# A dynamic convolution and a wavelet mixing layer: the second mixing product is issued a group later, its output gets two pairs of banks, and the first statistics loads are issued sooner

## Chip, cores and metric

The kernel runs on 1 core of a Trainium2 chip. The metric is the device time of one execution in microseconds. The engines are named as in the profile: PE (TensorE matmuls; PEld are its weight loads), DVE (VectorE), ACT (ScalarE), POOL (GpSimd) and SP (SyncE, which here only issues DMAs).

## What is computed

The input is 16 images of 64 channels with 112 x 112 pixels. Two residual layers follow each other, each on a group-normalised input:

```python
# layer 0: dynamic convolution, four expert kernels weighted per image
x = x + L0(gn(x))     # conv 3x3 with 4*64 outputs, out = einsum("bkohw,bk->bohw", conv, softmax(att))
# layer 1: one level of a dual-tree wavelet transform, a block-diagonal complex MLP on the bands, inverse
yl, yh = dtcwt_fwd(gn(x))          # row and column filters, four bands per direction
r1 = relu(xr @ w1[0] - xi @ w1[1] + b1[0]); i1 = relu(xr @ w1[1] + xi @ w1[0] + b1[1])
r2 = r1 @ w2[0] - i1 @ w2[1] + b2[0];       i2 = r1 @ w2[1] + i1 @ w2[0] + b2[1]
x = x + dtcwt_inv(yl, (r2, i2))
```

## The kernel before

Every engine has a program of its own, written by hand, and they meet in counting semaphores (`S["name"]`). An outer loop goes over the 16 images (`b`). Values are kept as a sum of two float16 parts, hi and lo: ACT casts to hi, DVE or POOL subtracts for lo, and PE multiplies the parts.

One image has these stages:

1. **Convolution.** 14 banks of 8 image rows (`conv_bank`, L382 and L388). PE alternates between two banks of PSUM, so bank kk waits for `x1_sum` of bank kk-2, which DVE gives after its two reads of that bank (`conv`: L979 to L983). Between two banks DVE also measures half a chunk of the next image (`measure`, L852, bn_stats on the tile `xc`). `xc` has two slots; `measure` waits until the chunk has come (`xc_in`).
2. **Columns** of the wavelet transform (`column_step`, L401 to L405, copies in L705 and L829).
3. **Mixing** (`mixing`), twice, for 32 channels each (`p` = 0 and 1, unit `u`). The 112 columns are cut into NG = 14 groups. Per group g: PE filters rows into Z (`row_step`, L421 to L426); ACT and DVE copy it out (`z_hi` L712, `z_lo` L993); PE does the first product (`mix1`, L440); ACT applies bias and ReLU into the tile `rt` (`r_full`, two instructions, L720); DVE casts `rt` (`r_hi`, L1000) and POOL subtracts (`r_lo`, L1208); PE does the second product (`mix2`, L454 and L461); ACT and DVE copy that out to Y (`y_hi` L728 and L730, `y_lo` two subtractions in L829). `rt` has one buffer: `r_full` of g waits for `r_lo` of g-1. R, which holds the hi and lo of `rt`, has two slots. The output Y of `mix2` lies in PSUM banks 4 and 7, for the last group in 5 and 6, so that `mix2` of g waits for `y_hi` and `y_lo` of g-1. Beside this, in p = 0, POOL copies a tile TL in steps 2 to 5 (`low_copy`, L1227), and every fourth step DVE, ACT and POOL make a part of the tile RP (`rp_full` in L829 with output `lt`, `rp_hi` L735, `rp_lo` L1218).
4. **Inverse** (`inverse`), after each mixing, with the stores of the output (L298) and the DMAs that lay the next image out for the convolution (`stack_rows` L276, `stack_pairs` L284).

In a mixing step the orders are: PE `row_step(g)`, `mix1(g-1)`, `mix2(g-2)`; ACT `z_hi(g)`, `r_full(g-1)`, `y_hi(g-2)`; DVE `z_lo(g)`, `r_hi(g-1)`, `y_lo(g-2)`; POOL `r_lo(g-1)`. Steps 2 to 5 are written out; steps 6 to 13 are a hardware loop of four steps on ACT, DVE and POOL (`pairs`, L239), whose branch has line 242. PE's steps are all written out.

SP issues all DMAs in one queue. At the end of an image its order is: stacks of the last chunk, the last store, the loop's branch, then the loads of chunks 0 and 1 of the next image's statistics (`measure_loads`, L262), which wait for `chunk_lo`, a count that the stack of the same chunk has waited for before.

## Time and profile before

| | us |
|---|---|
| median of 3 timed runs | 3830.45 (3824.07 to 3834.17) |
| the profiled execution | 3844.03 |
| its span, first to last instruction | 3842.2 |
| PE busy | 3447.6 (90%) |
| DVE, ACT, POOL busy | 2638.3 (69%), 2057.7 (54%), 1578.0 (41%) |

The rows below are of the profiled execution, with times from the start of its span. A timeline row gives start, duration, engine, line, operation, output<-input, shape, how many instructions were merged, and in brackets the idle time ahead of it on its engine and what ended that idle time.

### The profile page before, as it was taken

To read this page: it belongs to the slowest core of one execution; us is meant where nothing else is said; L and a number is where in the kernel's file an instruction comes from. 1 tells how busy PE (TensorE), PEld (TensorE's weight loads), DVE (VectorE), ACT (ScalarE), POOL (GpSimd) and SP (SyncE) were. 2 spreads that over 40 slices of the span, in tenths; PEclk is the share of its full clock that TensorE was granted. 3 is DMA by queue.
4 is the path that set the end of the run, shared out by engine and by line. 5 is a ranking of instruction groups with operands and counts; after the bars stand their busy time and mean duration, and the time that the engine had idled before them with its cause. 6 is when DMAs were issued, how large, how long until landed. Compare 5 with 4: busy or idle time off the path is not lost.

```text
span 3842.2 us, 145916 instructions
## 1 busy us (share of the span) xinstructions
PE 3447.6 (90%) x59253; PEld 3041.3 (79%) x59253; DVE 2638.3 (69%) x4421; ACT 2057.7 (54%) x3740; POOL 1578.0 (41%) x1420
## 2 busy tenths in 40 slices
PE   2899998989989899989999989999898988989988
PEld 2788787878878788777887778878787787878877
DVE  4776767767677676766757677676775767767676
ACT  1563645646365463655636556464664636646365
POOL 2543534344343443435425354353433434444343
PEclk8999999999999999999999999999999999999999
DMA  5133230322314123131332313323032230422314
GB/s 128 31 79 87 67 79 23 96 68 67 89 30 98 50 68 98 46 87 35 77 89 55 82 31 78 88 67 79 24 93 71 68 84 21 100 61 67 93 33 94
DMA packets 330290, 266.90 MB, mean 69 GB/s; under 512 B 266016, under 2 KB 297648, under 8 KB 329648
## 3 DMA queue, kind: packets, MB, share of 16 engines
q1 hardware_dynamic: 329648, 257.69, 27.6%
q8 instruction: 482, 7.90, 0.9%
q14 instruction: 160, 1.31, 0.1%
HBM read 122.62 MB, written 51.38 MB: 45 GB/s over the span
## 4 chain that ended last, share of the span: by engine, by line
issue 32%; PE 27%; POOL 21%; SPq 10%; DVE 4%; ACT 3%; DMA 2%; POOLq 1%; DVEq 0%; ACTq 0%
POOL R L1208 12%; PE PS L382 10%; PE PS L388 6%; POOL TL L1227 4%; SPq L284 4%; POOL RP L1218 3%; PE PS L497 3%; SPq L276 3%; PE PS L520 2%; DMA xc<-in_x 1%; PE PS L492 1%; SPq L298 1%; PE PS L483 1%; SPq L258 1%; ACT zr L720 1%
## 5 line engine op out<-in xcount | busy, mean ns | idle before, releaser
L1208 POOL TENSOR_TENSOR R<-zr,R 128x672 f16<-128x672 f32 x416 | 607.9, 1461 | 654.9 <-DVE R L1000 654.9
L829 DVE TENSOR_TENSOR Y<-PS,Y 128x256 f32 (+3 forms) x896 | 457.2, 552 | 203.4 <-ACT Y L728 202.2
L382 PE MATMUL PS<-w,xs 128*128 128x192 f16 (+2 forms) x6750 | 502.2, 234 | 99.4 <-DVE bank_sum L982 80.4
L382 PEld LDWEIGHTS PS<-w,xs 128*128 128x128 f16 x6750 | 483.0, 100 | 106.5 <-DVE bank_sum L982 85.0
L720 ACT ACTIVATE zr<-PS,b1s 128x448 f32<-128x448 f32 (+1 forms) x896 | 436.7, 540 | 205.6 <-POOL R L1208 175.5
L1212 POOL TENSOR_TENSOR xring<-xc,xring 128x896 f16<-128x896 f32 x112 | 205.7, 1837 | 828.1 <-ACT xring L751 828.1
L440 PE MATMUL PS<-zr,m1w 64*128 64x336 f16 x5376 | 464.6, 304 | 19.7 <-ACT zr L720 17.8
L993 DVE SCALAR_TENSOR_TENSOR zr<-PS,scol,zr 128x672 f16<-128x672 f32 x448 | 407.5, 913 | 98.2 <-ACT zr L712 94.3
L695 ACT CAST x<-PS 112x512 f32 (+1 forms) x224 | 131.3, 586 | 641.2 <-PE PS L388 641.2
L454 PEld LDWEIGHTS PS<-m2w,R 128*64 128x64 f16 x10752 | 224.0, 112 | 292.8 <-issue 201.5
L742 ACT CAST I<-PS 112x896 f16<-112x896 f32 x256 | 231.9, 906 | 381.4 <-PE PS L497 381.3
L829 DVE TENSOR_TENSOR I<-PS,I 112x896 f16<-112x896 f32 x256 | 279.1, 1090 | 218.7 <-ACT I L742 218.4
L497 PE MATMUL PS<-k_ihh,Y 128*128 128x112 f16 x6144 | 418.1, 213 | 0.0
L454 PE MATMUL PS<-m2w,R 128*64 128x64 f16 x10752 | 278.8, 197 | 153.8 <-DVE Y L829 77.5
L712 ACT ACTIVATE zr<-PS,scol 128x672 f16<-128x672 f32 x448 | 369.0, 825 | 65.3 <-PE PS L424 65.3
L1198 POOL TENSOR_TENSOR Y<-Y 112x512 f32<-112x512 f32 x208 | 264.1, 1270 | 318.2 <-ACT Y L701 314.3
L728 ACT CAST Y<-PS 128x512 f32 (+1 forms) x448 | 262.6, 586 | 219.8 <-PE PS L461 208.3
L461 PE MATMUL PS<-m2w,R 128*128 128x128 f16 x5376 | 378.0, 220 | 0.0
L421 PE MATMUL PS<-k_rowf,T 112*128 112x112 f16 x1792 | 352.1, 214 | 28.5 <-ACT T L705 10.0
L424 PE MATMUL PS<-k_rowf,T 112*128 112x224 f16 x1792 | 376.8, 259 | 0.0
L829 DVE TENSOR_TENSOR x<-PS,x 112x512 f32 (+1 forms) x224 | 154.3, 689 | 297.7 <-ACT Y L701 280.5
L440 PEld LDWEIGHTS PS<-zr,m1w 64*128 64x128 f16 x5376 | 229.3, 94 | 160.7 <-issue 23.5
(133 smaller groups left out, 7905.2 us busy)
## 6 DMA issues: line engine op xcount, KB each, us to landing
xc<-in_x SPq DMA_DIRECT2D x448, 224.0 KB, 3.6
xs<-xring SPq DMA_DIRECT2D x476, 114.0 KB, 3.3
out<-O SPq DMA_DIRECT2D x256, 196.0 KB, 2.6
xp<-xring SPq DMA_DIRECT2D x476, 57.0 KB, 2.5
zr<-in_cw SPq DMA_DIRECT2D x17, 864.0 KB, 4.4
Y<-in_x SPq DMA_DIRECT2D x14, 224.0 KB, 5.8
cw_last<-in_cw SPq DMA_DIRECT2D x1, 288.0 KB, 3.0
xc<-in_m1raw SPq DMA_DIRECT2D x1, 256.0 KB, 2.8
```

The lines of the kernel that those rows point to most:

```text
L382: mm(PS[:, 6 + slot, lo * C:(hi + 1) * C], xsw[:, bass.ds((kk * ROWS + row) * WP + dx, LW)], w16[:, w0:w0 + (hi - lo + 1) * C], start=(row ...
L421: mm(o[:, 0:112], low, f[:, 112:224], start=(part == 0), stop=False, skip_group_check=True)
L424: i = mm(o[:, 112:336], high, f[:, 0:224], start=False, stop=(part == 1), skip_group_check=True)
L440: i = mm(PS[:, 2 + jj, 0:JG * RW], m1w[r, p, hp, wpart, :], mv, start=(n == 0), stop=(n == 5))
L454: mm(o1[64 * hp:64 * hp + 64], R[:, slot, dpart, jj, 0:64], m2w[:, p, wpart, 64 * hp:64 * hp + 64], start=(jj == 0 and dpart + wpart == 0) ...
L461: i = mm(o2, R[:, slot, dpart, jj, 64:192], m2w[:, p, wpart, :], start=(jj == 0 and dpart + wpart == 0), stop=(jj == 2 * JG - 1 and dpart ...
L497: i = mm(hi, Y2w[:, bass.ds(((dpart * 2 + hp) * PC + ch) * W, LW)], k["ihh"][:, f * 224 + hp * 112:f * 224 + hp * 112 + 112], start=False, ...
L712: nc.scalar.activation(Z[:, slot, 0, :, :], PS[:, banks:banks + JG, 0:ZW], ACT.Copy, scale=scol[:, p:p + 1]).then_inc(S["z_hi"], 1)
L720: ins = nc.scalar.activation(rt[:, :, :, :].rearrange("p (j q) b i -> p q j (b i)", j=JG)[:, :, :, c0:c1], PS[:, 2:4, 0:JG * RW].rearrange ...
L829: return v.tensor_tensor(o, a, b_, op)
L993: v.scalar_tensor_tensor(Z[:, slot, 1, :, :], PS[:, banks:banks + JG, 0:ZW], scol[:, p:p + 1], Z[:, slot, 0, :, :], ALU.mult, ALU.subtract ...
L1208: v.tensor_tensor(bands(slot, 1), rt[:, :, :, :], bands(slot, 0), ALU.subtract).then_inc(S["r_lo"], 1)
```

## The change

- `mix2` of group g-3 stands in step g, between `row_step(g)` and `mix1(g-1)`. `y_hi` and `y_lo` of g-3 likewise stand ahead of `r_full(g-1)` and `r_hi(g-1)`. In the end of a mixing `rows_low(u, 1)` stands ahead of the last `mix2`.
- From group 3 on Y alternates between banks (5, 6) and (4, 7), and `mix2` waits for the copies of the group two before.
- Chunks 0 and 1 of the statistics are loaded by `first_loads_of`, ahead of the last store of the image before, and for image 1 ahead of the 16 small DMAs of the bias rows.
- All inner hardware loops (`pairs`) on ACT, DVE and POOL are written out; the loop over images stays.

```diff
-        Y_BANKS, Y_LAST = (4, 7), (5, 6)
+        Y_BANKS, Y_FIRST = ((4, 7), (5, 6)), 3
+        def y_banks(g):
+
+            return Y_BANKS[g % 2 if g >= Y_FIRST else 0]
...
-        def pairs(eng, first, last, body, unroll=2, skip=0):
-
-
-            with eng.Fori(skip, (last - first) // unroll) as t:
+        def pairs(first, last, body, unroll=2, skip=0):
+
+
+            for t in range(skip, (last - first) // unroll):
                 for o in range(unroll):
                     body(t * unroll + (first + o), o, t)
...
+            def first_loads_of(n, nn):
+
+                for q in range(2):
+                    sp.wait_ge(S["chunk_lo"], nn * NCH - 1 + q)
+                    sp.nop(nofuse=True)
+                    load_chunk(n, q)
+
             def measure_loads(n, nn):
 
-                for q in range(NCH + 2):
-                    if q >= 2:
-                        sp.wait_ge(S["bst_done"], nn * 2 * NCH + 2 * (q - 1))
-                    else:
-                        sp.wait_ge(S["chunk_lo"], nn * NCH - 1 + q)
+                for q in range(2, NCH + 2):
+                    sp.wait_ge(S["bst_done"], nn * 2 * NCH + 2 * (q - 1))
+                    sp.nop(nofuse=True)
                     load_chunk(n, q)
...
+                    if p == 1 and e == NE - 1:
+                        first_loads_of(later, nn + 1)
                     store(e)
...
+            first_loads_of(1, 1)
             sp.wait_ge(S["bias_lo"], 1)
...
+            def mix2(u, p, g, slot):
+
+                banks = y_banks(g)
                 pe.wait_ge(S["r_hi"], u * NG + g + 1)
-                if reuse:
-                    pe.wait_ge(S["y_hi"], u * NG + g)
-                    pe.wait_ge(S["y_lo"], u * NG + g)
+                if g != 0 and g != Y_FIRST:
+                    used = g - 1 if g < Y_FIRST else g - 2
+                    pe.wait_ge(S["y_hi"], u * NG + used + 1)
+                    pe.wait_ge(S["y_lo"], u * NG + used + 1)
...
                 mix1(u, p, 1, 1, True)
                 early()
-                mix2(u, p, 0, 0, False)
-                row_step(u, 3, 3)
-                mix1(u, p, 2, 0, True)
-                mix2(u, p, 1, 1, True)
-                between()
-
-                def step(g, o, t):
+                for g in range(3, NG):
                     row_step(u, g, g)
-                    mix1(u, p, g - 1, (o + 1) % 2, True)
-                    mix2(u, p, g - 2, o, True)
-                straight(4, NG, step)
-                mix1(u, p, NG - 1, 1, True)
-
+                    if g - 3 == Y_FIRST:
+                        small_read()
+                    mix2(u, p, g - 3, (g - 3) % 2)
+                    if g - 3 == 1:
+                        between()
+                    mix1(u, p, g - 1, (g - 1) % 2, True)
+                mix2(u, p, NG - 3, (NG - 3) % 2)
+                mix1(u, p, NG - 1, (NG - 1) % 2, True)
+
+                pe.wait_ge(S["z_lo"], (u + 1) * NG)
                 pe.wait_ge(S["rp_hi"], (u + 1) * NR)
                 pe.wait_ge(S["rp_lo"], (u + 1) * NR)
                 pe.wait_ge(S["tl_done"], (u + 1) * NTL)
                 rows_low(u, 0)
-                mix2(u, p, NG - 2, 0, True)
-                mix2(u, p, NG - 1, 1, False, Y_LAST)
+                mix2(u, p, NG - 2, (NG - 2) % 2)
+                pe.wait_ge(S["r_full"], (u + 1) * NG)
                 rows_low(u, 1)
+                mix2(u, p, NG - 1, (NG - 1) % 2)
...
-                def step(g, o, t, first=False):
-                    z_hi(u, p, g, o % 2)
+                for g in range(2, NG):
+                    z_hi(u, p, g, g % 2)
+                    if g >= 3:
+                        y_hi(u, g - 3, y_banks(g - 3))
                     r_full(u, p, g - 1)
-                    y_hi(u, g - 2)
-                    if first:
+                    if g == 2:
                         rp_hi(u, 0)
-                    if o == 2:
-                        rp_hi(u, t + 1)
-                for o in range(4):
-                    step(2 + o, o, 0, o == 0)
-                pairs(act, 2, NG, step, unroll=4, skip=1)
+                    if g % 4 == 0:
+                        rp_hi(u, g // 4)
+                y_hi(u, NG - 3, y_banks(NG - 3))
                 r_full(u, p, NG - 1)
-                y_hi(u, NG - 2)
-                y_hi(u, NG - 1, Y_LAST)
+                y_hi(u, NG - 2, y_banks(NG - 2))
+                y_hi(u, NG - 1, y_banks(NG - 1))
...
-                def step(g, o, t, reuse=True):
-                    z_lo(u, p, g, o % 2)
-                    if not reuse:
+                for g in range(2, NG):
+                    z_lo(u, p, g, g % 2)
+                    if g == 2:
                         scales[1]()
                         rp_full(u, p, 0, False)
-                    r_hi(u, g - 1, (o + 1) % 2, reuse)
-                    y_lo(u, g - 2)
-                    if o == 1:
-                        rp_full(u, p, t + 1)
-                for o in range(4):
-                    step(2 + o, o, 0, o > 0)
-                between()
-                pairs(dve, 2, NG, step, unroll=4, skip=1)
-                r_hi(u, NG - 1, 1)
+                    if g >= 3:
+                        y_lo(u, g - 3, y_banks(g - 3))
+                    r_hi(u, g - 1, (g - 1) % 2, g > 2)
+                    if g % 4 == 3 and g // 4 + 1 < NR:
+                        rp_full(u, p, g // 4 + 1)
+                    if g - 3 == 1:
+                        between()
+                y_lo(u, NG - 3, y_banks(NG - 3))
+                r_hi(u, NG - 1, (NG - 1) % 2)
                 dve.wait_ge(S["r_hi"], (u + 1) * NG)
                 tt(bands(1, 1), rt[:, :, :, :], bands(1, 0), ALU.subtract).then_inc(S["r_lo"], 1)
-                y_lo(u, NG - 2)
-                y_lo(u, NG - 1, Y_LAST)
+                y_lo(u, NG - 2, y_banks(NG - 2))
+                y_lo(u, NG - 1, y_banks(NG - 1))
```

PE, one step of a mixing (the tiles: T gives Z, `zr` is Z in SBUF, `R` the rectified values). Before:

```order
L424 MATMUL PS<-k_rowf,T 128x224
L440 MATMUL PS<-zr,m1w 128x336 [waits r_full,z_hi]
L440 MATMUL PS<-zr,m1w 128x336 x7
L440 MATMUL PS<-zr,m1w 128x336 [waits z_lo]
L440 MATMUL PS<-zr,m1w 128x336 x3
L454 MATMUL PS<-m2w,R 64x32x2 [waits y_lo,y_hi,r_hi]
L454 MATMUL PS<-m2w,R 64x32x2 x15
L454 MATMUL PS<-m2w,R 64x32x2 [waits r_lo]
L454 MATMUL PS<-m2w,R 64x32x2 x7
L461 MATMUL PS<-m2w,R 128x64x2 x12
```

PE, the same place now:

```order
L437 MATMUL PS<-k_rowf,T 128x224
L469 MATMUL PS<-m2w,R 64x32x2 [waits y_lo,y_hi,r_hi]
L469 MATMUL PS<-m2w,R 64x32x2 x15
L469 MATMUL PS<-m2w,R 64x32x2 [waits r_lo]
L469 MATMUL PS<-m2w,R 64x32x2 x7
L476 MATMUL PS<-m2w,R 128x64x2 x12
L453 MATMUL PS<-zr,m1w 128x336 [waits r_full,z_hi]
L453 MATMUL PS<-zr,m1w 128x336 x7
L453 MATMUL PS<-zr,m1w 128x336 [waits z_lo]
L453 MATMUL PS<-zr,m1w 128x336 x3
```

The second product has moved ahead of the first, and it is that of one group earlier.

DVE, one step out of the hardware loop of a mixing (`zr` is Z or, as input of the cast, `rt`). Before:

```order
L993 SCALAR_TENSOR_TENSOR zr<-PS,scol,zr 128x672 [waits z_hi]
L999 REGISTER_ALU [waits r_full]
L1000 CAST R<-zr 128x12x56 [waits m2_done]
L829 ISA [waits y2_hi]
L829 TENSOR_TENSOR Y<-PS,Y 128x64x8
L829 ISA [waits y_hi]
L829 TENSOR_TENSOR Y<-PS,Y 128x32x8
```

DVE, such a step now:

```order
L1009 SCALAR_TENSOR_TENSOR zr<-PS,scol,zr 128x672 [waits z_hi]
L845 TENSOR_TENSOR Y<-PS,Y 128x64x8 [waits y2_hi]
L845 TENSOR_TENSOR Y<-PS,Y 128x32x8 [waits y_hi]
L1016 CAST R<-zr 128x12x56 [waits m2_done,r_full]
L1008 REGISTER_ALU
```

The cast stands behind the two subtractions, and the register instruction that stood between the wait for `r_full` and the cast is gone.

SP, the end of the loop over images (`xp` is the last stack). Before:

```order
L284 DMA xp<-xring 64x4x114 x4
L297 REGISTER_ALU
L298 ISA [waits o_ready]
L298 DMA out<-O 112x4x112
L344 REGISTER_ALU
L344 COMPARE_AND_BRANCH
```

SP, the same place now:

```order
L293 DMA xp<-xring 64x4x114 x4
L269 ISA
L262 ISA [waits chunk_lo]
L262 DMA xc<-in_x 64x896
L262 ISA
L262 DMA xc<-in_x 64x896
L262 ISA [waits chunk_lo]
L262 DMA xc<-in_x 64x896
L262 ISA
L262 DMA xc<-in_x 64x896
L306 REGISTER_ALU
L307 ISA [waits o_ready]
```

The four loads, which stood behind the branch, stand ahead of the last store.

## Rows read from the trace of the kernel before

**Rows 1.** The page: engine, busy us, share of the span, instructions.
```profile
PE 3447.6 (90%) x59253; PEld 3041.3 (79%) x59253; DVE 2638.3 (69%) x4421; ACT 2057.7 (54%) x3740; POOL 1578.0 (41%) x1420
```

**Rows 2.** Timeline of ACT, mixing p = 1 of image 4: r_full of groups 0 and 13.
```profile
1168.69 0.97 ACT L720 ACTIVATE zr<-PS,b1s 128x448 f32<-128x448 f32 x2
...
1211.48 0.63 ACT L720 ACTIVATE zr<-PS,b1s 128x448 f32<-128x448 f32 x1 [0.85 <-POOL R L1208]
```

**Rows 3.** Timeline of all engines, the same mixing, groups 1 and 2.
```profile
1171.85 0.97 ACT L720 ACTIVATE zr<-PS,b1s 128x448 f32<-128x448 f32 x2 [1.45 <-POOL R L1208]
...
1172.86 0.51 DVE L1000 CAST R<-zr 128x672 f16<-128x672 f32 x1 [0.62 <-ACT zr L720]
...
1173.44 1.46 POOL L1208 TENSOR_TENSOR R<-zr,R 128x672 f16<-128x672 f32 x1 [1.69 <-DVE R L1000]
...
1175.00 0.63 ACT L720 ACTIVATE zr<-PS,b1s 128x448 f32<-128x448 f32 x1
```

**Rows 4.** Timeline of all engines, the same mixing, in the hardware loop.
```profile
1184.56 0.97 ACT L720 ACTIVATE zr<-PS,b1s 128x448 f32<-128x448 f32 x2 [0.24 <-POOL R L1208]
...
1187.80 0.64 ACT L720 ACTIVATE zr<-PS,b1s 128x448 f32<-128x448 f32 x1 [0.32 <-POOL R L1208]
```

**Rows 5.** Timeline of PE, the same mixing: mix2 of two groups.
```profile
1198.07 0.57 PE L454 MATMUL PS<-m2w,R 128*64 128x64 f16 x24 [0.32 <-DVE Y L829]
...
1201.48 0.57 PE L454 MATMUL PS<-m2w,R 128*64 128x64 f16 x24 [0.33 <-DVE Y L829]
```

**Rows 6.** Timeline of DVE, the same mixing: y_lo in the hardware loop.
```profile
1200.32 1.02 DVE L829 TENSOR_TENSOR Y<-PS,Y 128x512 f32 x2 [0.82 <-ACT Y L728]
```

**Rows 7.** Timeline of ACT, the same mixing: y_hi of the same group.
```profile
1199.54 0.59 ACT L728 CAST Y<-PS 128x512 f32 x1 [0.67 <-PE PS L461]
```

**Rows 8.** Timeline of POOL, mixing p = 0 of image 4, steps 4 to 6.
```profile
1092.80 1.47 POOL L1208 TENSOR_TENSOR R<-zr,R 128x672 f16<-128x672 f32 x1
...
1095.19 2.17 POOL L1227 COPY TL<-T 112x896 f16<-112x896 f16 x2
1097.33 1.46 POOL L1208 TENSOR_TENSOR R<-zr,R 128x672 f16<-128x672 f32 x1
```

**Rows 9.** Timeline of ACT, the same mixing: r_full of groups 6 and 13.
```profile
1102.86 0.97 ACT L720 ACTIVATE zr<-PS,b1s 128x448 f32<-128x448 f32 x2 [0.68 <-POOL R L1208]
...
1126.18 0.97 ACT L720 ACTIVATE zr<-PS,b1s 128x448 f32<-128x448 f32 x2 [0.85 <-POOL R L1208]
```

**Rows 10.** Timeline of DVE, the same mixing: r_hi of groups 2 and 3.
```profile
1086.88 1.16 DVE L1000 CAST R<-zr 128x672 f16<-128x672 f32 x1
...
1091.51 0.49 DVE L1000 CAST R<-zr 128x672 f16<-128x672 f32 x1
```

**Rows 11.** Timeline of all engines, start of image 6's convolution.
```profile
1484.09 0.39 SPq L298 DMA_DIRECT2D out<-O  x1
...
1485.19 7.63 SPq L258 DMA_DIRECT2D xc<-in_x  x5
...
1489.84 0.63 DVE L852 BATCH_NORM_STATS2 bst<-xc 128x448 f32 x1 [2.92 <-DMA xc<-in_x]
...
1491.71 1.01 PE L382 MATMUL PS<-w,xs 128*128 128x64 f16 x13 [1.25 <-DVE bank_sum L982]
```

**Rows 12.** Waits from 104 us to the end: us in total, times, longest.
```profile
PE PS L382 <- DVE bank_sum L982: 53.1, 25, 4.1
```

**Rows 13.** Stages of image 5's convolution: us, busy of PE, PEld, DVE, ACT, POOL, then PE clock.
```profile
1254.00:1258.00 4.00, 4.00 (x34) 3.56 (x32) 2.30 (x4) 0.00 (x0) 1.55 (x2) 0.57 0.59 148
```

**Rows 14.** Timeline of all engines, first image's convolution.
```profile
68.21 11.05 SPq L342 DMA_DIRECT2D x<-I  x16
79.70 8.08 SPq L258 DMA_DIRECT2D xc<-in_x  x6
84.15 0.63 DVE L852 BATCH_NORM_STATS2 bst<-xc 128x448 f32 x1 [21.50 <-DMA xc<-in_x]
```

**Rows 15.** Timeline of SP, the end.
```profile
3839.21 0.40 SPq L298 DMA_DIRECT2D out<-O  x1
```

More of the change, by code:

```diff
@@ L533, in shift_sums, with mixing @@
                 i.then_inc(S["shift_sums"], 1)
-            def mixing(u, p, sums, early, between):
+            def mixing(u, p, sums, early, between, small_read):
                 if p == 0:
@@ L723, in r_full, with y_hi @@
                 ins.then_inc(S["r_full"], 1)
-            def y_hi(u, g, banks=Y_BANKS):
+            def y_hi(u, g, banks):
                 act.wait_ge(S["m2_done"], u * NG + g + 1)
@@ L1000, in r_hi, with y_lo @@
                 v.tensor_copy(bands(slot, 0), rt[:, :, :, :]).then_inc(S["r_hi"], 1)
[L1002 removed]
+            def y_lo(u, g, banks):
                 dve.wait_ge(S["y2_hi"], u * NG + g + 1)
```

23 lines of the change are left out of this document (12 added, 11 removed).

## Prediction

> **What bounds the kernel now.** I read the page first: PE is busy for 90% of the span [rows 1]. That is a mean over stages, and PE cannot get less work from this change, since every matmul stays. So the question is in which stages PE waits, and for what. The view of all waits, grouped, names two places that the change touches: the mixing, where PE waits ahead of the second product, and the first banks of each convolution, where it waits for DVE's `bank_sum` (53.1 us in 25 waits over images 1 to 15 [rows 12]).
>
> In the **mixing** I followed one unit engine by engine. From `r_full` of group 0 to that of group 13 it takes 1211.48 - 1168.69 = 42.79 us for 13 steps, 3.29 us a step [rows 2]. Two loops compete for this number.
>
> The loop over Y: PE's `mix2` starts at 1198.07 and again at 1201.48, 3.41 us later, both times after a wait of 0.32 or 0.33 us for `y_lo` [rows 5]. `y_hi` starts at 1199.54 and `y_lo` ends at 1200.32 + 1.02 = 1201.34, just ahead of the next `mix2` [rows 6, 7]. So here the one buffer of Y sets the pace. Without the wait PE's step would be at most 3.41 - 0.32 = 3.09 us.
>
> The loop over `rt`: `r_full` on ACT at 1171.85, cast on DVE at 1172.86, subtraction on POOL at 1173.44 for 1.46 us, and the next `r_full` at 1175.00 [rows 3]. That is 3.15 us in which none of the three could start sooner, because `rt` has one buffer. Inside the hardware loop the same goes round in 1187.80 - 1184.56 = 3.24 us [rows 4]; the 0.09 us more is the register instruction between DVE's wait and its cast.
>
> In p = 0 POOL is the bound of the first steps: `r_lo` at 1092.80 and 1097.33 are 4.53 us apart with the copy of TL between them and no idle time [rows 8]. From group 6 to group 13 it is again the mixed pace: 1126.18 - 1102.86 = 23.32 us for 7 steps [rows 9].
>
> At the **start of a convolution** PE's third bank waits 1.25 us for DVE, and DVE stood idle for 2.92 us until the first chunk of statistics had come, 1489.84 - 1485.19 = 4.65 us after SP began to issue it [rows 11]. In the first image that wait is 21.50 us, because 16 small DMAs of 11.05 us stand ahead of the loads [rows 14].
>
> **The change part by part.**
>
> Second pair of banks for Y, and `mix2` one group later. The wait of 0.32 us goes. What is late next is the loop over `rt`, and it is untouched: 3.15 us, a little above PE's 3.09 us. I therefore let a step fall to 3.15 us and not further. Written out, the steps of the former hardware loop lose the 0.09 us too; the DVE order shows both waits on the cast itself. In every fourth step ACT also makes `rp_hi`; its five operations then fill 1175.00 - 1171.85 = 3.15 us already [rows 3], so I give these steps 3.20 us. For p = 1: 10 x 3.15 + 3 x 3.20 = 41.10, 1.69 us less. For p = 0, from group 6 on: 5 x 3.15 + 2 x 3.20 = 22.15, 1.17 us less; the POOL-bound steps stay. That is 2.86 us an image, **45.8 us** in 16.
>
> `y_lo` now stands ahead of the cast on DVE. It costs nothing while it ends first. From the start of `y_hi` to the end of `y_lo` it is 1201.34 - 1199.54 = 1.80 us [rows 6, 7]. ACT does 0.97 us of `y_hi` (0.59 and a shorter one) and 0.97 us of `r_full` [rows 3] in that time, so the cast could start some 1.9 us after `y_hi` does. The cover is 0.1 to 0.2 us where ACT runs without a gap, more in plain steps. Beyond it, each 0.1 us costs 20 x 16 x 0.1 = 32 us.
>
> The end of a mixing. `r_full`, cast, subtraction, `mix2`, `y_hi` and `y_lo` of group 13 follow each other in both versions. `rows_low(u, 1)` only changes from covering the wait behind `mix2` to covering the one ahead of it. I take nothing, and bound it by -0.1 to +0.6 us (its 12 matmuls) a unit, up to 19 us.
>
> First loads ahead of the last store. They follow the last stack at once, which is where the store began before: 1485.19 - 1484.09 = 1.10 us sooner [rows 11]. They wait for a count that SP has seen already. If the transfer takes as long as now, DVE's measurement and PE's third bank move by 1.10 us. Where PE ran that part at the half clock it was not waiting for DVE: in image 5 the stretch from 1254 to 1258 us has a granted clock of 0.57 with PE busy all of its 4.00 us [rows 13]. Granting three such images, 12 x 1.10 = **13.2 us**. The bounds are 0 (the transfers ahead of it in the queues take the gain) and 15 x 1.25 = 19 us (all of the third bank's waits [rows 11]). The second bank's wait, about half of the 53.1 us [rows 12], comes from DVE's return to the head of its loop over images, which stays.
>
> The first image. The loads start at 68.21 and not at 79.70, so DVE's measurement comes 11.49 us sooner [rows 14]; I take **11.4 us**. The next chunk's load is still behind the 16 small DMAs and comes at about 68.2 + 2.8 + 11.1 = 82 us, and DVE wants it two banks later, near 85 us, so it costs DVE a little and PE, which has two more banks to do, nothing.
>
> The end. The last store is issued at 3839.21 [rows 15], and four loads now stand ahead of it: 4 x 11.05 / 16 = **2.8 us** more [rows 14].
>
> Written-out loops elsewhere: in the convolution ACT, DVE and POOL wait for PE, so I take nothing.
>
> Sum: 45.8 + 13.2 + 11.4 - 2.8 = 67.6 us less. Against the profiled execution (3844.03 us, span 3842.2) this gives 3776.4 us. That execution is 13.6 us above the median of the timed runs, so for the median I subtract the same from 3830.45 and get **3763 us**.
>
> **A rule against the order on DVE.** In the steps of p = 0 in which POOL copies TL the cast of group 2 took 1.16 us and that of group 3 took 0.49 us [rows 10]: it depends on where in POOL's work it falls. The new order puts the cast behind `y_lo`, some 0.1 us later, in these four steps. The Trainium skill (SBUF — State Buffer, who interferes with whom) says that DVE and GpSimd share a pair of ports under an exclusive lock which the first holds for its whole instruction. By that rule a cast that comes just after a copy has begun is held until its end, half of 2.17 us, in four steps of 16 images, 69 us, and nothing would be left of the gain. By the row it is 1.16 - 0.49 = 0.67 us a step, and in the sum I take 0, since POOL has no idle time there that the cast could end later than.
>
> **The rivals.**
> - *The loop over `rt` keeps 3.24 us.* The register work may only move. Then p = 1 saves 42.79 - (3 x 3.15 + 7 x 3.24 + 3 x 3.29) = 0.79 us and p = 0 23.32 - (5 x 3.24 + 2 x 3.29) = 0.54 us, together 21 us: 3787 us. For it: only the first steps were ever seen at 3.15 us. Against: they are the ones without that instruction. This is also how the change would not do what it says.
> - *The early loads are no sooner in images 1 to 15.* The stacks ahead of them are still in transfer. 13 us less gain: 3776 us.
> - *The lock.* The cast is held for 0.67 us in four steps of p = 0 and POOL starts later by that much: 4 x 16 x 0.67 = 43 us back: 3806 us.
> - *The clock.* PE ran banks at the half clock after idle times at the start of a convolution. With the idle time cut, some of these go: a stretch like that of [rows 13] loses 4.00 x 0.43 = 1.7 us, and one in nearly every image would be about 20 us: 3743 us.
> - *Slower.* `y_lo` is late and carries the cast with it. If all of its 1.02 us [rows 6] came onto the loop, 20 x 16 x 1.02 = 326 us would be added: 4089 us. It decides the sign from 67.6 / 320 = 0.21 us a step. Against it: `mix2` is issued ahead of `mix1` on PE, so Y's input is ready about a microsecond before that of `r_full`.
>
> **How the numbers follow.** Chances: forecast 0.55, loop at 3.24 us 0.12, loads not sooner 0.12, lock 0.08, clock 0.08, slower 0.05. The range from 3740 to 3800 us takes in all but the lock and the slower case. A change of 0.3%, 11 us, is about what a measurement of this kernel can tell from none. All cases but the last lie below 3819 us; the lock with the bounds of the end of a mixing could reach it. Faster 0.91, same 0.03, slower 0.06.
>
> **What the profile after would show.** `r_full` starts 3.15 us apart in the written-out steps, and PE's waits ahead of `mix2` for DVE are gone; PE would wait ahead of `row_step` or `mix1`. DVE's cast starts 1.0 us after `r_full`, not later. DVE's first bn_stats of an image waits 1.1 us less, that of the first image about 10 us. SP's last store is 2.8 us nearer to the end. I would be wrong if casts were late behind `y_lo`, if DVE or POOL took longer beside each other than above, or if PE, close behind at 3.09 us, had waits that these rows don't show.

## The result and the profile after

| | before | after |
|---|---|---|
| median of the timed runs, us | 3828.66 | 3806.99 |
| the profiled execution, us | 3844.03 | 3802.53 |
| PE's mean granted clock | 0.992 | 0.987 |

The ratio is 0.9941, with a 95% interval from 0.9923 to 0.9958: 22 us less where 67.6 were forecast, and 7 us above the upper end of the range. The two profiled executions differ by 41.5 us, because that of before was long (its timed runs lie between 3824.07 and 3834.17) and that of after is the shortest of its four. I therefore compare medians and ratios for totals, and profiles for steps.

First the page of after, engines, which answers to [rows 1] (the columns are the same):

```profile
PE 3470.3 (91%) x59253; PEld 3047.4 (80%) x59253; DVE 2640.2 (69%) x4421; ACT 2047.6 (54%) x3740; POOL 1593.9 (42%) x1420
```

The same matmuls keep PE busy for 22.7 us longer, and POOL is busy for 15.9 us longer with the same number of instructions. Something got slower in place: PE stood at the lower clock for 101.9 us in all, against 64.0 before. The waits of PE from 104 us to the end, in total, times and longest, answer to [rows 5, 12]:

```profile
PE PS L434 <- DVE zr L1009: 97.4, 128, 2.1
PE PS L395 <- DVE bank_sum L998: 32.6, 22, 3.4
```

The wait for `y_lo` ahead of `mix2` is gone, as forecast. In its place PE waits 97.4 us for `z_lo` ahead of `row_step` (L434). In the kernel before, the wait for `y_lo` was 77.5 us, 240 times 0.32 us. (Waits of 0.15 us or less are not in this list.) `bank_sum` fell from 53.1 us to 32.6.

The plain steps are as forecast. This is the timeline of after, p = 1 of image 4, the loop over `rt` [rows 3, 4]:

```profile
1171.85 0.97 ACT L737 ACTIVATE zr<-PS,b1s 128x448 f32<-128x448 f32 x2 [0.30 <-POOL R L1224]
...
1172.85 0.51 DVE L1016 CAST R<-zr 128x672 f16<-128x672 f32 x1 [0.52 <-ACT zr L737]
...
1173.44 1.46 POOL L1224 TENSOR_TENSOR R<-zr,R 128x672 f16<-128x672 f32 x1 [1.69 <-DVE R L1016]
...
1175.00 0.97 ACT L737 ACTIVATE zr<-PS,b1s 128x448 f32<-128x448 f32 x2 [0.33 <-POOL R L1224]
```

Again 3.15 us from `r_full` to `r_full`, and the cast starts 0.03 us after `r_full` ends (1171.85 + 0.97). The next step of the same timeline is the one that goes wrong:

```profile
1176.00 0.51 DVE L1016 CAST R<-zr 128x672 f16<-128x672 f32 x1 [0.55 <-ACT zr L737]
...
1176.42 0.62 DVE L845 TENSOR_TENSOR lt<-k_lowf,gst 112x448 f32<-112x448 f32 x1
1176.59 1.77 POOL L1224 TENSOR_TENSOR R<-zr,R 128x672 f16<-128x672 f32 x1 [1.69 <-DVE R L1016]
```

`rp_full` (output `lt`) now stands directly behind the cast. It begins 0.17 us ahead of `r_lo`, and `r_lo` takes 1.77 us instead of 1.46. This happens in five of the six steps of an image with `rp_full` behind a cast; in the sixth, shown below, POOL was first and `rp_full` is the one that is held. The steps were (means over images 1 to 15, `r_full` to `r_full`, us):

| | unit | steps 0 to 12 |
|---|---|---|
| before, p = 1 | 42.80 | 3.15 3.15 3.15 3.27 3.15 3.24 3.24 3.62 3.25 3.29 3.41 3.68 3.19 |
| after, p = 1 | 42.27 | 3.15 3.14 3.51 3.43 3.15 3.15 3.46 3.14 3.24 3.15 3.46 3.15 3.15 |
| before, p = 0 | 46.69 | 3.25 3.15 4.50 3.98 4.50 3.98 3.24 3.28 3.25 3.28 3.41 3.67 3.19 |
| after, p = 0 | 47.19 | 3.62 3.14 4.52 6.00 3.15 4.01 3.46 3.14 3.24 3.15 3.46 3.15 3.15 |

Unit p = 0 got longer. The step of 6.00 us is this stretch of image 4, timeline of after, all engines (the twelve rows of `row_step` shown by their first):

```profile
1073.31 2.17 POOL L1243 COPY TL<-T 112x896 f16<-112x896 f16 x2
...
1074.58 2.80 DVE L845 TENSOR_TENSOR lt<-k_lowf,gst 112x448 f32<-112x448 f32 x1
...
1075.44 1.46 POOL L1224 TENSOR_TENSOR R<-zr,R 128x672 f16<-128x672 f32 x1
1076.84 2.27 POOL L1243 COPY TL<-T 112x896 f16<-112x896 f16 x2
1076.99 0.97 ACT L737 ACTIVATE zr<-PS,b1s 128x448 f32<-128x448 f32 x2 [1.26 <-POOL R L1224]
1077.30 0.91 DVE L1009 SCALAR_TENSOR_TENSOR zr<-PS,scol,zr 128x672 f16<-128x672 f32 x1
...
1078.27 0.22 PE L434 MATMUL PS<-k_rowf,T 112*128 112x112 f16 x1 [2.07 <-DVE zr L1009]
...
1079.63 1.46 POOL L1224 TENSOR_TENSOR R<-zr,R 128x672 f16<-128x672 f32 x1 [0.53 <-DVE R L1016]
1079.66 1.45 DVE L887 SCALAR_TENSOR_TENSOR sm<-sm 128x1 f32<-128x1 f32 x1
```

`rp_full`, 0.62 us in most other steps, takes 2.80 us beside POOL's copy of TL and `r_lo`. It was held there before as well, but took 1.87 us on average. So `z_lo` and the next cast are late, and PE idles for 2.07 us. One more thing of the same kind is seen below it: an operation of the variance on one column (L887) takes 1.45 us, exactly until `r_lo` ends; alone it takes 0.22 us, and in the kernel before it took 1.22. The same stretch by windows (us, busy time of PE, PEld, DVE, ACT and POOL, then PE's granted clock, the DMA engines' share and GB/s):

```profile
1071.00:1076.00 5.00, 4.22 (x76) 3.19 (x70) 4.38 (x5) 3.87 (x8) 5.00 (x5) 1.00 0.01 3
1076.00:1079.00 3.00, 0.93 (x16) 0.74 (x12) 3.00 (x4) 1.42 (x3) 3.00 (x3) 1.00 0.00 0
1079.00:1083.00 4.00, 3.93 (x51) 2.64 (x49) 3.90 (x9) 1.68 (x3) 3.47 (x5) 0.57 0.00 0
```

After three microseconds with 0.93 us of matmuls, PE runs most of the next four at half its clock, 1.2 GHz. It does so once in the mixing of every image; the mixing of before had no such stretch. What it costs is measured below, behind e6; it is far less than the window suggests.

### The profile page after: what moved, and what is told of

It is laid out like the page before. It is cut to its first block, busy times and chain, and to the rows that moved or that the text cites. A ratio compares the mean times of both kernels' runs of the same rounds, so it can differ in the third digit from the quotient of the medians.

```text
span 3800.7 us, 142835 instructions
## 1 busy us (share of the span) xinstructions
PE 3470.3 (91%) x59253; PEld 3047.4 (80%) x59253; DVE 2640.2 (69%) x4421; ACT 2047.6 (54%) x3740; POOL 1593.9 (42%) x1420
## 4 chain that ended last, share of the span: by engine, by line
issue 34%; PE 28%; POOL 21%; SPq 9%; DVE 3%; ACT 3%; DMA 2%; POOLq 1%; DVEq 0%; ACTq 0%
POOL R L1224 12%; PE PS L395 10%; PE PS L401 7%; POOL TL L1243 5%; POOL RP L1234 3%; PE PS L512 3%; SPq L293 3%; SPq L285 3%; PE PS L535 2%; PE PS L507 1%; PE PS L498 1%; DMA xc<-in_x 1%; SPq L307 1%; ACT zr L737 1%; DVE R L845 1%
## 5 line engine op out<-in xcount | busy, mean ns | idle before, releaser
L1224 POOL TENSOR_TENSOR R<-zr,R 128x672 f16<-128x672 f32 x416 | 632.0, 1519 | 637.1 <-DVE R L1016 637.1
L845 DVE TENSOR_TENSOR Y<-PS,Y 128x512 f16<-128x512 f32 (+1 forms) x896 | 455.7, 550 | 48.0 <-ACT Y L745 37.3
L434 PE MATMUL PS<-k_rowf,T 112*128 112x112 f16 x1792 | 357.4, 217 | 116.5 <-DVE zr L1009 97.4
L712 ACT CAST x<-PS 112x512 f16<-112x512 f32 x224 | 131.1, 585 | 602.1 <-PE PS L401 602.1
L1016 DVE CAST R<-zr 128x672 f16<-128x672 f32 x448 | 248.2, 554 | 207.8 <-ACT zr L737 196.2
L476 PE MATMUL PS<-m2w,R 128*128 128x128 f16 x5376 | 387.0, 223 | 0.0
L434 PEld LDWEIGHTS PS<-k_rowf,T 112*128 112x128 f16 x1792 | 175.4, 98 | 238.1 <-DVE zr L1009 174.0
L845 DVE TENSOR_TENSOR x<-PS,x 112x512 f16<-112x512 f32 x224 | 154.3, 689 | 293.0 <-ACT Y L718 276.9
L745 ACT CAST Y<-PS 128x512 f16<-128x512 f32 x448 | 263.0, 587 | 170.8 <-PE PS L476 163.2
```

The source lines that it names most:

```text
L434: mm(o[:, 0:112], low, f[:, 112:224], start=(part == 0), stop=False, skip_group_check=True)
L476: i = mm(o2, R[:, slot, dpart, jj, 64:192], m2w[:, p, wpart, :], start=(jj == 0 and dpart + wpart == 0), stop=(jj == 2 * JG - 1 and dpart ...
L845: return v.tensor_tensor(o, a, b_, op)
L1224: v.tensor_tensor(bands(slot, 1), rt[:, :, :, :], bands(slot, 0), ALU.subtract).then_inc(S["r_lo"], 1)
```

## Experiments

Each was timed 4 to 12 times beside the kernel before. "Ratio" is to it, with its 95% interval; p = 0 and p = 1 are the means of the two mixings over images 1 to 15.

| kernel | median us | ratio | p = 0 | p = 1 |
|---|---|---|---|---|
| after | 3806.99 | 0.9941 (0.9923 to 0.9958) | 47.19 | 42.27 |
| e1 `rp_full` ahead of the cast | 3795.78 | 0.9922 (0.9909 to 0.9936) | 47.27 | 41.85 |
| e2 `rp_full` clear of TL | 3804.48 | 0.9941 (0.9928 to 0.9955) | 47.36 | 42.30 |
| e3 after, loads as before | 3827.88 | 1.0007 (0.9997 to 1.0017) | 47.07 | 42.27 |
| e4 before, early loads | 3809.41 | 0.9954 (0.9941 to 0.9968) | 46.70 | 42.80 |
| e5 variance back | 3829.50 | 1.0003 (0.9994 to 1.0011) | 47.57 | 43.23 |
| e6 `rp_full` and variance clear | 3782.93 | 0.9880 (0.9863 to 0.9896) | 45.52 | 42.34 |
| e7 TL spread, order of after | 3758.28 | 0.9819 (0.9801 to 0.9837) | 42.97 | 41.98 |
| e8 before, loops written out | 3788.29 | 0.9893 (0.9878 to 0.9908) | 46.04 | 41.54 |
| e9 before, loops and loads | 3777.34 | 0.9863 (0.9848 to 0.9878) | 46.06 | 41.59 |
| e10 after, both mends | 3777.36 | 0.9874 (0.9854 to 0.9893) | 45.48 | 41.96 |
| e11 e9 with TL spread | 3722.65 | 0.9722 (0.9708 to 0.9735) | 42.87 | 41.55 |
| e12 e9 with two pairs for Y | 3773.74 | 0.9849 (0.9830 to 0.9869) | 46.05 | 41.55 |

### Which part of the change does what

**e3** and **e4** split the change into mixing and loads.

The diff is e3's against after; e4 is the kernel before with these lines the other way round.

```diff
-                for q in range(2, NCH + 2):
+                for q in range(NCH + 2):
...
-                    if p == 1 and e == NE - 1:
-                        first_loads_of(later, nn + 1)
...
-            first_loads_of(1, 1)
```

> The changed kernel with the loads where they were before: the order of the mixing, the Y banks and the written-out loops alone. If the mixing is worth what the segments of the two traces say (first unit +0.5, second unit -0.5, the rest -0.3 us an image), it gives 0 to 8 us: ratio 0.998 to 1.000. If it is worth the 45.8 us that were forecast and the loads cost something instead: ratio 0.988. The conv segment returns from 47.75 to 49.6 us if all of its gain is from the loads; what stays of it is from the written-out loops.

> The kernel before with the early loads alone. By the sum on record: -13.2 -11.4 +2.8 = -22 us, ratio 0.994. By the segments of the two traces (conv 1.9 us an image shorter, first image 11.3, end +4): -35 us, ratio 0.991. Conv segment 48.5 us by the first, 47.75 by the second; the mixing as before, 46.7 and 42.8 us.

The loads alone give 17 us. All the rest of the change, the mixing with its written-out loops, gives nothing: 1.0007. From the first to the last matmul of a convolution it is 51.99 us in e3 and 51.23 in after (means over images 1 to 15), so the early loads took 0.76 us an image there, not the 1.9 that the two first profiles seemed to say: the profiled execution of before had longer convolutions (53.10).

**e8** takes one more part out of the mixing.

```diff
-            with eng.Fori(skip, (last - first) // unroll) as t:
+            for t in range(skip, (last - first) // unroll):
                 for o in range(unroll):
                     body(t * unroll + (first + o), o, t)
```

> The kernel before with its inner hardware loops written out and nothing else. By the sum on record the conv loops give 0; the mixing's back edges stand in the steps of 3.62 and 3.68 us at places 8 and 12 of a unit, which the written-out form brings to 3.25 if the back edge is their cause: 0.8 us a unit, 26 us in all, if nothing else takes it. By the two traces so far the gain is 0 to 10 us: 3817 to 3827 us. A loss of over 10 us would say that fetching more code costs more than the back edges.

It gives 41 us, where 0 to 10 were expected and 26 at most, and twice as much as the whole change, with Y's one pair of banks and all waits of before. The mixings gain 0.65 and 1.26 us an image, some 31 us in all. Two timelines show how, ACT and DVE in p = 1 of image 4. First before, in its hardware loop, the cast that follows the `r_full` of [rows 4]:

```profile
1185.66 0.51 DVE L1000 CAST R<-zr 128x672 f16<-128x672 f32 x1 [0.36 <-ACT zr L720]
```

Then e8 at the same place of the unit:

```profile
1184.35 0.97 ACT L720 ACTIVATE zr<-PS,b1s 128x448 f32<-128x448 f32 x2 [0.32 <-POOL R L1208]
...
1187.49 0.97 ACT L720 ACTIVATE zr<-PS,b1s 128x448 f32<-128x448 f32 x2 [0.29 <-POOL R L1208]
```

```profile
1188.50 0.51 DVE L1000 CAST R<-zr 128x672 f16<-128x672 f32 x1 [0.35 <-ACT zr L720]
```

Before, the cast came 0.13 us after the end of `r_full` (1184.56 + 0.97 = 1185.53). In e8 it comes 0.04 us after it (1187.49 + 0.97 = 1188.46), and the step is 3.14 us. At the loop's back edges in p = 1 the same gap was 0.38 and 0.44 us on average; it is 0.17 in e8.

That is the loop over `rt`. The loop over Y got shorter by more. In the kernel before, `mix2`, `y_hi` and `y_lo` each wait for the one before them, in a circle [rows 5, 6, 7]: `mix2` takes 1.34 us, `y_hi` starts 0.13 us later, `y_lo` 0.77 us after `y_hi` starts, takes 1.02 us, and the next `mix2` starts 0.15 us behind it. That is 3.41 us, and in the hardware loop of p = 1 the means from one `mix2` to the next are 3.41 us each time, across the back edges too. The same circle in e8, from the timelines of PE, ACT and DVE:

```profile
1187.38 0.57 PE L454 MATMUL PS<-m2w,R 128*64 128x64 f16 x24
...
1188.77 0.58 ACT L728 CAST Y<-PS 128x512 f16<-128x512 f32 x1 [0.30 <-PE PS L461]
1189.38 1.02 DVE L829 TENSOR_TENSOR Y<-PS,Y 128x512 f16<-128x512 f32 x2 [0.38 <-ACT Y L728]
...
1190.55 0.57 PE L454 MATMUL PS<-m2w,R 128*64 128x64 f16 x24
```

`y_hi` now starts 0.04 us behind `mix2` and `y_lo` 0.62 us behind the start of `y_hi`; the circle takes 3.17 us on average, beside 3.15 for `rt`. So Y's one buffer did set the pace of the hardware loop, as the prediction read it, and writing the loops out took 0.24 of the 0.26 us that it cost. And PE's wait for `y_lo`, from the waits of e4 and of e8 (both with the order of before):

```profile
PE PS L463 <- DVE Y L838: 77.6, 240, 0.5
```

```profile
PE PS L454 <- DVE Y L829: 12.8, 48, 0.5
```

The wait that the new order was to remove was already down to a sixth once the loops were written out; most of the others are still there, at 0.08 us each, too short for the list. In the convolution PE's wait for `bank_sum` is down as well, 33.0 us against 53.1, so this edit and the early loads may partly gain the same time.

**e9** is the change without its new order: e8 with the edit of e4, but for the program's last wait for the loads, which e9, e11 and e12 leave out. The end of the program is as long without it (46.59 us from the last `r_full` to the end, 46.65 in e4).

> The changed kernel without its new order: the kernel before with the loops written out and the early loads, second mixing two groups behind, one pair of Y banks, PE waiting for y_lo as before. Theory 3 (the wait for y_lo was never on the path; what shortened the plain steps from 3.24 to 3.15 us is the written-out loops alone, and the new order costs): ratios multiply to 0.9893 x 0.9954 = 0.985, 3771 us, 36 us under the changed kernel; first unit 46.0, second unit 41.5 us. Rival (loops and loads gain the same microseconds at the conv start, so they don't add, and the order is neutral): 3785 to 3800 us.

3777.34 us, 30 us under the changed kernel: the order costs 0.9941 / 0.9863 = 1.0079, with the two intervals some 0.2% either way. Without the early loads it is 1.0007 / 0.9893 = 1.0115, 44 us. Loops and loads together are within the intervals of their product (0.985), so whether they share a gain stays open.

**e12** asks what the second pair of banks is worth by itself.

Its diff is against e9.

```diff
-        Y_BANKS, Y_LAST = (4, 7), (5, 6)
+        Y_BANKS, Y_FIRST = ((4, 7), (5, 6)), 4
...
-                if reuse:
-                    pe.wait_ge(S["y_hi"], u * NG + g)
-                    pe.wait_ge(S["y_lo"], u * NG + g)
+                if g != 0 and g != Y_FIRST + 1:
+                    used = g - 1 if g <= Y_FIRST else g - 2
+                    pe.wait_ge(S["y_hi"], u * NG + used + 1)
+                    pe.wait_ge(S["y_lo"], u * NG + used + 1)
```

> The kernel with written-out loops and early loads (order of before, second mixing two groups behind), and now two pairs of banks for Y from group 4 on, so that mix2 waits for the copies of the group two before. It takes away PE's wait for y_lo and nothing else. Theory 3 (the wait of 0.3 us was slack of the loop over rt, and PE only waits elsewhere instead): no gain, 0.985 to 0.988 of the kernel before, 3772 to 3782 us, units 46.0 and 41.6 us, steps of 3.15 us; PE's wait for y_lo is gone from the list and a wait for r_full, z_hi, r_hi or r_lo is longer instead. The forecast's reading (that wait sets the pace of the steps over 3.15 us): the steps of 3.27 go to 3.15, 0.3 to 0.5 us a unit, 10 to 16 us: 3761 to 3768 us.

The mixings are 46.05 and 41.55 us, against 46.06 and 41.59: no gain in a step; the intervals of the totals overlap. PE's waits, first e9, then e12:

```profile
PE PS L462 <- POOL R L1216: 60.1, 95, 0.9
...
PE PS L462 <- DVE Y L837: 12.6, 48, 0.5
PE PS L429 <- DVE zr L1001: 12.3, 63, 0.2
...
PE PS L462 <- DVE R L1008: 11.5, 32, 0.4
```

```profile
PE PS L468 <- POOL R L1228: 61.4, 95, 0.9
...
PE PS L433 <- DVE zr L1012: 20.4, 96, 0.2
...
PE PS L468 <- DVE R L1019: 16.6, 32, 0.5
```

The 12.6 us for Y are gone, and the other three went from 83.9 to 98.4 us. With the loops written out PE is given its work at the pace of the loop over `rt`; take one wait from it and it waits elsewhere. This is not a test of the banks in the kernel before, where Y's circle took 3.41 us: no run has two pairs of banks and hardware loops together.

### Why the order costs

**e1** moves `rp_full` on DVE and nothing else of after.

```diff
+                    if g % 4 == 3 and g // 4 + 1 < NR:
+                        rp_full(u, p, g // 4 + 1)
                     r_hi(u, g - 1, (g - 1) % 2, g > 2)
-                    if g % 4 == 3 and g // 4 + 1 < NR:
-                        rp_full(u, p, g // 4 + 1)
```

> The changed kernel, but in each third step of four rp_full stands ahead of the cast instead of behind it. Theory 1 (rp_full, which reads two operands in SBUF, holds up r_lo on GpSimd): r_lo is back from 1.77 to 1.46 us in every step, the steps of 3.46 us at places 7 and 11 of a unit go to 3.15 to 3.25, a unit is 0.4 to 0.6 us shorter there, 32 units give 13 to 20 us, so 3783 to 3794 us, 0.985 to 0.990 of the kernel before. Rival (the 3.46 us come from elsewhere, as from the PE or from ScalarE's order): the steps stay at 3.4 to 3.5, time 3803 to 3810 us.

Timelines of DVE and of POOL in e1, p = 1 of image 4:

```profile
1170.33 0.61 DVE L845 TENSOR_TENSOR lt<-k_lowf,gst 112x448 f32<-112x448 f32 x1
1170.95 0.51 DVE L1016 CAST R<-zr 128x672 f16<-128x672 f32 x1
```

```profile
1171.55 1.46 POOL L1224 TENSOR_TENSOR R<-zr,R 128x672 f16<-128x672 f32 x1 [1.69 <-DVE R L1016]
```

`r_lo` is back at 1.46 us and the steps of 3.46 are 3.15 and 3.23. Theory 1 holds for these steps; the step of 3.51 gains nothing (3.62), since its cast is now 0.51 us late behind `rp_full`. That leaves 0.42 us a unit in p = 1. In p = 0 nothing is won: PE idles for 2.78 us beside the TL copies and its clock falls in 13 of 16 images (mean 0.984). The total is 2 us above the expected range, and its interval overlaps that of after.

**e2** tried to keep the clock, by taking `rp_full` out of the steps with a TL copy. The diff is against after; ACT's `rp_hi` and POOL's `rp_lo` follow one step behind.

```diff
+        RP_STEPS = ((6, 8, 11), (3, 7, 11))
...
-                    if g % 4 == 3 and g // 4 + 1 < NR:
-                        rp_full(u, p, g // 4 + 1)
+                    if g in RP_STEPS[p]:
+                        rp_full(u, p, RP_STEPS[p].index(g) + 1)
```

> The changed kernel, but in the first unit of an image rp_full(1) moves from step 3 to step 6, and rp_full(2) from 7 to 8, so that no rp_full runs beside the low copies TL of GpSimd. Theory 2 (rp_full waits 2.2 us for the TL copies, PE then idles 2.1 us and its granted clock falls for 3.4 us): no half clock within the first unit's mixing, mix2 back at 1.34 us, the two steps of 3.15 + 6.00 us at places 4 and 5 come to 6.6 to 7.2, 2.0 to 2.5 us an image, 32 to 40 us in all: 3766 to 3775 us, mean granted clock 0.991 or more. Rival (the clock falls there by itself, or the TL copies hold up the cast alone by as much): 3795 to 3808 us, clock 0.987.

A miss: no gain. The timeline of DVE tells why; what had stood behind `rp_full` now takes its place:

```profile
1074.28 1.45 DVE L888 SCALAR_TENSOR_TENSOR sm<-sm 128x1 f32<-128x1 f32 x1
...
1076.05 0.92 DVE L1010 SCALAR_TENSOR_TENSOR zr<-PS,scol,zr 128x672 f16<-128x672 f32 x1
```

The variance waits for `r_lo` on POOL, `z_lo` is late again, and the clock falls again, here for longer (from the windows of e2):

```profile
1074.50:1078.00 3.50, 0.98 (x9) 0.91 (x10) 3.43 (x7) 1.00 (x3) 2.98 (x3) 0.77 0.00 0
1078.00:1083.00 5.00, 5.00 (x58) 3.36 (x56) 2.25 (x4) 1.98 (x4) 3.75 (x4) 0.50 0.01 3
```

**e5** puts the variance back behind step 5, and in p = 1 the attention's one operation with it; **e6** has e2's schedule, puts the variance ahead of the cast, and its power on POOL after the last step. First DVE in e5 against after, then DVE in e6 against e2.

```diff
-                    if g - 3 == 1:
+                    if g == 5:
                         between()
```

```diff
+                    if g == 5:
+                        between()
...
                     r_hi(u, g - 1, (g - 1) % 2, g > 2)
...
-                    if g - 3 == 1:
-                        between()
```

> The changed kernel, but the four small variance operations of VectorE (in the second unit: the hidden layer's one) stand where they stood before, behind step 5 instead of step 4. Theory 2b (what makes PE idle in the first unit is whatever small VectorE operation with two operands in SBUF stands behind a cast, so that it waits for r_lo or for a TL copy and then holds up the next z_lo; here rp_full(1) still waits 2.8 us at step 3): the fall of the clock stays in each image, first unit 46.5 to 47.5 us, total 3797 to 3810 us. Rival (the variance at its new place is what tips it): no half clock in the first unit's mixing, its steps 4 and 5 together under 8 us, 3785 us or less.

> The changed kernel with the schedule of rp_full moved clear of the TL copies as before, and now also the variance ahead of the cast in step 5, where r_lo and the TL copies are done, and its power on GpSimd after the last step. Theory 2b: nothing on VectorE is held up by GpSimd but the casts (1.1 us beside TL), PE's idle time before a row step stays under 1 us, no half clock in the first unit's mixing: its steps 4, 5 and 6 come to at most 3.5 us each, first unit 43 to 44.5 us instead of 47.2, 45 to 65 us in all, 3740 to 3762 us. Rival (the clock falls in the first unit because of the steps of 3.5 to 4.5 us themselves): half clock stays, first unit 46 or more, 3790 to 3805 us.

e5 keeps the half clock in 12 of 16 images and loses 24 us more: in the new order PE waits for these small results ahead of `mix2` of group 3, with `mix1` behind it, so that p = 1 has a step of 4.10 us. e6 gains 23 us on after (0.988 against 0.9941), less than expected, because the steps with TL copies still take 4.52, 3.72, 3.72 and 4.02 us. PE's longest wait in this unit is 1.07 us, and the clock is whole in the windows of the same image:

```profile
1076.00:1080.00 4.00, 3.58 (x69) 2.62 (x68) 3.12 (x5) 2.76 (x7) 3.52 (x4) 1.00 0.01 4
1080.00:1084.00 4.00, 2.95 (x60) 2.23 (x58) 3.14 (x6) 2.42 (x6) 1.89 (x2) 1.00 0.00 0
```

e6 takes away the held operations and the fall of the clock at once. e3, which has the mixing of after, tells them apart: PE waits 2.04 to 2.08 us at the same place in all its 16 images, but its clock fell in only 11. Image 4 is one where it did not; the two windows answer to the last two of after, above:

```profile
1086.10:1089.10 3.00, 0.93 (x16) 0.72 (x12) 3.00 (x4) 1.43 (x3) 3.00 (x3) 1.00 0.00 0
1089.10:1093.10 4.00, 3.11 (x61) 2.26 (x60) 3.90 (x9) 2.65 (x5) 3.46 (x5) 1.00 0.00 0
```

Of images 1 to 15, p = 0 takes 47.13 us in the ten with the fall and 46.95 in the five without (steps 3 and 4 together 9.09 and 8.90). So the fall itself costs 0.18 us an image here. Without it PE waits another 0.82 us for `z_lo` in the next step; with it most of the slower matmuls lie in that wait. The rest of the 1.67 us by which e6's p = 0 is shorter than that of after goes with the held DVE operations. In e1, where PE waits longer and the clock often falls for longer, the same comparison gives 47.47 and 46.46, so the price is not fixed.

**e10** has e6's schedule and e1's edit.

> The changed kernel, order and all, with both mends at once: rp_full ahead of the cast and clear of the TL copies in the first unit, and the variance ahead of the cast in step 5 with its power at the end. Theory 3's second half (the order costs its 36 us by r_lo beside rp_full and by the clock's fall in the first unit, and by nothing else of size): the gains of the two mends add, 11 + 24 us: 3767 to 3777 us, ratio 0.984 to 0.987, equal to the run without the order within 6 us. Rival (the written-out, longer code or three groups of lag cost by themselves): 3783 us or more.

3777.36 us is the median of three timings, 3777.14 to 3784.41; a fourth was 12690.86 us, and the trace, which is of another execution, can't say why. The ratio of 0.9874 beside e9's 0.9863 says that with both mends the new order costs and gains nothing that can be measured. By units it is not quite a draw: p = 1 still takes 0.37 us more than in e9 (0.47 more in the one step where the cast is late behind `rp_full`, a little less elsewhere). And p = 0 takes 0.58 us less, perhaps because `rp_full` (1.82 us) and the variance (1.22 us) are held up there in e9 as well. Whether the mends would gain as much in the order of before was not tested.

### What beats both

The steps of p = 0 with a TL copy are bound by POOL: `r_lo` and a copy take 1.46 + 2.17 = 3.63 us [rows 8], more than a step of 3.15. **e7** and **e11** give the copies out by halves. The diff is POOL's in e11 against e9. e7 is after with e1's `rp_full` and e6's variance, halves in the same way, but in steps `(3, 5, 6, 7, 9, 10, 11, 13)` and none ahead of step 2.

```diff
+        TL_STEPS = (3, 6, 7, 9, 10, 11, 12)
...
+                if p == 0:
+                    low_half(u, 0)
+                for g in range(2, NG):
+                    r_lo(u, g - 1, (g - 1) % 2)
...
+                    if p == 0 and g in TL_STEPS:
+                        low_half(u, TL_STEPS.index(g) + 1)
+                after()
```

> The changed kernel with four moves: rp_full ahead of the cast in both units; the TL copies of the first unit one half a step (steps 3, 5, 6, 7, 9, 10, 11, 13) instead of a whole one in steps 2 to 5; the variance ahead of the cast in step 5; its power after the last step. Both theories: every step of both units between 3.15 and 3.5 us, r_lo 1.46 us and the cast 0.5 us everywhere, first unit 42 to 43 us (47.2 in the changed kernel), second unit 41.6 to 41.9: 5 us an image, 3715 to 3735 us, ratio 0.971 to 0.976. Against: if a TL half still lies beside a cast or the end of the mixing waits for the last half, first unit 44 to 45, 3750 to 3770 us.

e7's copies keep the order of T's elements inside a row of TL, so that it computes something else, and its time stands beside the others only for the schedule. p = 0 came to 42.97 us, as expected, but the total lies above the expected 3715 to 3735 us. The stage behind p = 0 grew from 42.43 to 44.18 us; that it waits for the last half, in step 13, is the likely reason, since e11, whose last half is in step 12, has 42.56 there.

> The kernel without the new order (loops written out, early loads) and with the TL copies of the first unit given out one half a step (ahead of step 2, then in steps 3, 6, 7, 9, 10, 11, 12), the power of the variance after the last step. A whole copy beside r_lo is 3.4 us of GpSimd in steps of 3.15, a half 2.4: the steps of 4.5, 3.98, 4.5, 3.98 us come to 3.15 to 3.4, first unit 42.0 to 43.0 instead of 46.0, 50 to 60 us in all: 3712 to 3725 us. Against: halves beside rp_full or at the end hold something up: 3730 to 3745 us.

3722.65 us, 106 us under the kernel before and 84 under the changed one. POOL in p = 0 of image 4, e11:

```profile
1050.88 1.46 POOL L1217 TENSOR_TENSOR R<-zr,R 128x672 f16<-128x672 f32 x1 [0.69 <-DVE R L1009]
1052.28 1.38 POOL L1247 COPY TL<-T 112x896 f16<-112x896 f16 x1
1054.15 1.46 POOL L1217 TENSOR_TENSOR R<-zr,R 128x672 f16<-128x672 f32 x1 [0.49 <-DVE R L1009]
```

`r_lo` follows `r_lo` after 3.27 us, against 4.53 in [rows 8], and POOL now has idle time.

## Why the prediction was wrong

- **"Second pair of banks for Y ... The wait of 0.32 us goes. What is late next is the loop over `rt`."** The wait went and plain steps are 3.15 us, and the reading of [rows 5, 6, 7] was right: Y's circle of 3.41 us set the pace of the hardware loop. What failed is to whom the gain was given. The prediction took 0.09 us of the hardware loop's cost out of the loop over `rt` and overlooked what the same form cost in Y's, ahead of `y_hi` and `y_lo` (0.24 us). Written out, with one pair of banks, Y's circle takes 3.17 us. So e8 gets 41 us by the loops alone, and e12 gets nothing in a step by the banks: 0.02 us were left to get.
- **The cost of the new order, put at nothing** apart from a late `y_lo`. This is the step that made the total wrong. The loops gained 41 us, and the order took 44 (e3 against e8; 30 with the early loads, after against e9), so that the mixing part (e3) gave 0 where 45.8 us were forecast. In the profiles the two mixings are 1.8 us an image longer by the order, 28 to 29 us; where the rest of the 44 lies is open. The next two points say where.
- **"In every fourth step ... I give these steps 3.20 us."** It looked at ACT, which makes `rp_hi`, and not at DVE, where `rp_full` changed its neighbour. The steps take 3.46 to 3.51 us, with `r_lo` at 1.77 us; e1 shows the cause. In p = 1 that is 0.83 of the 1.17 us between the forecast 41.10 and the measured 42.27. Another 0.28 is a step of 3.43 us that has nothing to do with the order: it is 3.54 in e8.
- **"The POOL-bound steps stay."** The first six steps of p = 0 went from 23.36 to 24.44 us. `rp_full` at 2.80 us instead of 1.87 and the variance at 1.45 us put `z_lo` and the cast off: steps 3 and 4 take 9.15 us where before had 8.48, of which the clock's fall is some 0.2 (e3). 0.37 us more is step 0, as in all written-out kernels. From group 6 on p = 0 gained 0.57 us of the forecast 1.17, for the reason of the point above.
- **The lock as a rival** was held to be a matter of the cast, and it struck there no more than before: the cast behind `y_lo` starts 0.03 us after `r_full` ends, 0.51 us long, in every step of p = 1, and beside TL two casts of an image take 1.18 and 1.09 us where three took 1.16, 1.16 and 0.79. It struck the operations that stand behind the cast. That its 3806 us lie beside the measured 3807 is no proof of it.
- **`y_lo` ahead of the cast costs nothing**: right, by the same rows. The slower rival never came near.
- **The loop over `rt` keeps 3.24 us**: refuted; in all written-out kernels its plain steps are 3.14 to 3.15 (in the new order one step of a unit is 3.24).
- **The loads.** Forecast 13.2 + 11.4 - 2.8 = 21.8 us; after against e3 21 us, e4 against before 17. The convolutions gain 0.76 us in each of 15 images, 11.4 us in all. In the first image DVE's measurement came 11.0 us sooner (73.16 against 84.15) [rows 14]. The rows of after:

```profile
68.77 2.48 SPq L262 DMA_DIRECT2D xc<-in_x  x4
71.29 11.08 SPq L354 DMA_DIRECT2D x<-I  x16
...
73.16 0.63 DVE L868 BATCH_NORM_STATS2 bst<-xc 128x6 f32<-128x448 f32 x1 [10.19 <-DMA xc<-in_x]
```

- **The end.** Forecast 2.8 us. From the start of DVE's last output to the end of the span it was 3842.2 - 3837.05 = 5.2 us and is 3800.7 - 3790.85 = 9.9, so 4.7. The last store is issued 3.15 us later behind that output than before (3796.16 - 3790.85 = 5.31, against 3839.21 - 3837.05 = 2.16 [rows 15]), which is the four loads and a gap, close to the forecast; the other 1.5 us lie behind its issue and were not forecast:

```profile
3793.15 2.77 SPq L262 DMA_DIRECT2D xc<-in_x  x4
3796.16 0.38 SPq L307 DMA_DIRECT2D out<-O  x1
```

- **Written-out loops in the convolution, "nothing".** Probably too low. e8's convolution takes 51.93 us against 53.10, and its `bank_sum` waits are 20 us less. In the first banks DVE is late, not PE, so the cover that the prediction named is missing there. How much of this is the loops, and how much the long profile of before, stays open.

## What to carry to other kernels

When two loops run side by side, add up both piece by piece, gaps included, before a gain is given to a change: here 0.24 of the 3.41 us of Y's circle were gaps that the hardware loops brought along, and the written-out loops, which came along as a detail, took them away without a second buffer. So test an edit that comes along by itself; it may hold the whole gain. When an order is changed, list for each instruction its new neighbour on the other engine as well, small ones too: here one behind the cast meets GpSimd's work. And a stretch at the lower clock looks dear in the profile; compare executions or images with and without it before it is blamed.
